# Graph network on one core: how many scattered writes GpSimd keeps in flight

## The chip, the cores and the metric

The kernel runs on one core of one Trainium2 chip, in one launch. The metric is device time in microseconds (us), from the start of the program to its end on the core. Below, PE is TensorE (its weight loads are PEld), DVE is VectorE, ACT is ScalarE, POOL is GpSimd, and SP is SyncE, which issues the large transfers.

## The reference

The program is a graph network over 3125 nodes with 256 features and 53125 edges. Four graph layers and four feed-forward layers alternate, each on the layer norm of `x` and each added to `x`. The two graph layers that matter here are the third and the fourth:

```
def _L2_gnn_ref(x, edge_row, edge_col, edge_val, weight_l, bias_l, weight_r, bias_r):
    h = x @ weight_l
    msgs = edge_val[:, None] * h[edge_col]
    agg = jax.ops.segment_sum(msgs, edge_row, num_segments=N)
    return agg + bias_l + x @ weight_r + bias_r

def gcn_conv(x, W, b, src, dst, num_nodes):          # twice in _L3_gnn_ref
    h = x @ W
    s, d = concatenate([src, loop]), concatenate([dst, loop])
    deg = segment_sum(ones, d)
    norm = dinv[s] * dinv[d]                          # dinv = deg ** -0.5
    return segment_sum(h[s] * norm[:, None], d) + b
```

Both are products with a sparse matrix of nodes by nodes: in the third layer its entry is the sum of the edge weights between two nodes, in the fourth the number of edges between them.

## The kernel before

Nodes lie in 26 tiles of 128, edges in `ET` = 416 columns of 128 (one edge to a partition). The program is a row of stages; each is a block with one instruction stream for each engine, and at the end of a block all engines meet at a barrier. Within a block engines wait for each other by semaphores.

The third and the fourth graph layer are computed as dense products. For that the kernel builds two matrices in device memory: `edge_weights` (float32) and `edge_counts` (bfloat16). SP clears both with large transfers. Then POOL puts the entries in: for each of the 416 columns of edges, one indirect DMA writes 128 single elements, each to the address in `share_cell` (or `cell`). The functions `place_weights` (its DMA is line 144) and `place_counts` (line 134) issue columns `lo` to `hi`, and the stages call them in pieces beside other work:

- `place_weights`: columns 0 to 160 in the first feed-forward layer (`layer0_ffn`; 20 of them ahead of 26 additions on POOL), 160 to 180 in `edge_softmax`, 180 to 416 in `weighted_sum` (line 1474), both in the second graph layer.
- `place_counts`: 0 to 20 in the routing of the second feed-forward layer, 12 to each of its 8 experts (20 to 116), 116 to 356 in `weighted_products` of the third graph layer (line 2581), 356 to 386 in the norm and gate ahead of the third feed-forward layer, and 386 to 416 in its routing.

Within a call the pace is set by two semaphores, called lanes. Column t raises lane t mod 2 by 16 when its DMA has landed. Ahead of column t POOL waits until lane t mod 2 has all that was issued on it earlier, so until column t - 2 has landed. At most two of these DMAs are in flight. Readers of the matrices wait on SP for the full count of both lanes.

Four stages matter for what follows.

`weighted_sum` makes the second graph layer's sums. For each of 416 tiles ACT builds a one-hot tile (lines 1500 and 1504), DVE multiplies rows by weights (line 1519), PE runs four matmuls (line 1484), and DVE adds the result to the sums (line 1533); each of these waits for the one before it through semaphores. SP loads the rows (104 transfers) and clears `edge_counts` (25). At the end PE transposes (line 1491) and DVE adds 25 tiles (line 1538). POOL adds a bias (line 1473) and then places columns 180 to 416.

`weighted_products` multiplies with `edge_weights`. SP loads 56 pieces of it into 6 buffers, each as soon as PE is through with the piece 6 before it (line 2569). For each piece PE runs 8 products, 16 records of matmuls in the profile (line 2594). After pieces 28 and 56 ACT copies 8 banks out (line 2608), each copy waiting for that bank's last product. POOL gathers four tiles (line 2579) and places columns 116 to 356. The stage that follows is `layer2_sums` (first matmul at line 2632).

`sum_edges` (first graph layer, L496 on POOL, L555 on PE, L569 on ACT, L671 on DVE) and `edge_scores` (second graph layer, L1187 on POOL, L1235 on PE, L1245 on ACT) gather 416 columns of rows with indirect DMAs of POOL. The change doesn't touch them.

## Time and profile before

| | |
|---|---|
| median of 3 runs | 4601.56 us (4599.88 to 4619.49) |
| profiled execution | 4601.56 us, of it 4599.8 us from the first to the last instruction |
| PE busy | 3306.7 us, 72% |
| DVE busy | 1956.1 us, 43% |
| ACT busy | 1198.3 us, 26% |
| POOL busy | 2015.7 us, 44% |

The device time and the span differ by 1.8 us, which lie around the first and the last instruction. Busy time is the time in which an engine executes. It doesn't count time in which an instruction waits for a semaphore, and a matmul's end is modelled, so that for PE the starts of instructions, and the time at which others see its results, are surer than its ends. Times in the text are us from the start of the span.

The stages follow each other: 44 to 668 is `sum_edges`, 709 to 1085 the first feed-forward layer, 1140 to 1863 `edge_scores`, 1881 to 2001 the softmax, 2005 to 2481 `weighted_sum`, 2483 to 2849 the second feed-forward layer, 2888 to 3321 `weighted_products`, 3323 to 3375 `layer2_sums`, and then the third feed-forward layer, the fourth graph layer and the fourth feed-forward layer.

### The profile page before, as it was taken

Reading aid. Unit: us, or ns where it says so; the run is one execution under the profiler, and the core shown is the slowest. Engines: PE = TensorE matmul, PEld = TensorE weight load, DVE = VectorE, ACT = ScalarE, POOL = GpSimd, SP = SyncE. Lnnn points to the kernel's source line nnn. Section 1 sums busy time; section 2 is a strip of 40 time slices with the busy share of each in tenths; the row PEclk is TensorE's granted clock in tenths of the full one; section 3 lists DMA queues with packets and bytes.
Section 4 is the critical chain, followed back from the end, with each engine's and each line's share of the span. In section 5 each row is a group of like instructions: output and inputs, shape, how many; then the busy total and the mean of one; then the engine's idle time right before and its main releaser. Section 6 shows DMA issues by size and latency. Waiting matters only on the chain. (4 is left out here: it accounts for less than half of the span.)

```text
span 4599.8 us, 50306 instructions
## 1 busy us (share of the span) xinstructions
PE 3306.7 (72%) x14651; PEld 2298.0 (50%) x14651; DVE 1956.1 (43%) x5106; ACT 1198.3 (26%) x3021; POOL 2015.7 (44%) x2028
## 2 busy tenths in 40 slices
PE   3888887177878888348833686798054968999796
PEld 2666665066444455136621454454043744448685
DVE  5554458403666667899833123100044443211201
ACT  2444441023222222148831111000021212103231
POOL 4666656710555555644464554345635421000121
PEclk8666668588888888669966798899576989998898
DMA  4444441002766667147711322543031234332112
GB/s 159 154 161 160 154 166 36 1 1 67 201 194 197 193 192 203 50 141 242 237 58 60 103 88 73 186 150 100 0 124 41 65 96 164 144 108 83 49 37 76
DMA packets 278411, 542.57 MB, mean 118 GB/s; under 512 B 61218, under 2 KB 187110, under 8 KB 277508
## 3 DMA queue, kind: packets, MB, share of 16 engines
q1 hardware_dynamic: 199876, 396.17, 25.5%
q0 software_dynamic: 78272, 143.18, 11.5%
q8 instruction: 130, 2.13, 0.2%
q14 instruction: 133, 1.09, 0.1%
HBM read 370.70 MB, written 168.47 MB: 117 GB/s over the span
## 5 line engine op out<-in xcount | busy, mean ns | idle before, releaser
L1235 PE MATMUL bank<-layer_gnn_h_nodes,layer_gnn_s_onehot_t 128*128 x1664 | 546.3, 456 | 105.1 <-issue 62.7
L144 POOL DMA_INDIRECT edge_weights<-shares,share_cell x416 | 460.2, 1106 | 269.6 <-DMA edge_weights<-shares,share_cell 158.2
L1187 POOL DMA_INDIRECT layer_gnn_s_rows<-gat_rows,src_cols x416 | 401.1, 964 | 370.5 <-DMA kept_rows<-layer_gnn_s_rows 209.7
L134 POOL DMA_INDIRECT edge_counts<-repeats,count_cell x416 | 419.8, 1009 | 270.7 <-DMA edge_counts<-repeats,count_cell 166.0
L496 POOL DMA_INDIRECT layer_gnn_sum_rows<-xn_rows,src_cols x416 | 423.9, 1019 | 199.9 <-issue 102.9
L1235 PEld LDWEIGHTS bank<-layer_gnn_h_nodes,layer_gnn_s_onehot_t 128*128 128x128 f32 x1664 | 316.4, 211 | 201.9 <-issue 127.8
L555 PE MATMUL bank<-layer_gnn_sum_onehot,layer_gnn_sum_rows 128*128 128x128 f32 x1664 | 370.9, 387 | 63.9 <-issue 46.5
L1484 PE MATMUL bank<-layer_gnn_w_onehot,layer_gnn_w_part 128*128 128x128 f32 x1664 | 293.8, 305 | 121.7 <-issue 67.8
L555 PEld LDWEIGHTS bank<-layer_gnn_sum_onehot,layer_gnn_sum_rows 128*128 128x128 f32 x1664 | 322.0, 282 | 116.7 <-issue 81.4
L1484 PEld LDWEIGHTS bank<-layer_gnn_w_onehot,layer_gnn_w_part 128*128 128x128 f32 x1664 | 226.0, 198 | 189.7 <-issue 96.9
L2594 PE MATMUL bank<-layer_gnn_b_weights,xn_nodes 128*128 128x400 f32 x768 | 261.2, 503 | 65.6 <-DMA layer_gnn_b_weights<-edge_weights 65.6
L1245 ACT ACTIVATE layer_gnn_s_enc<-bank 128x256 f32<-128x256 f32 x416 | 154.9, 384 | 584.6 <-PE bank L1228 341.5
L671 DVE TENSOR_TENSOR edge_sums_turned<-edge_sums_turned,bank 128x256 f32 x416 | 174.1, 419 | 301.9 <-remote 130.3
L1264 DVE TENSOR_TENSOR layer_gnn_s_mix<-bank,layer_gnn_s_enc 128x256 f32<-128x256 f32 x416 | 176.4, 424 | 255.3 <-PE bank L1235 136.2
L569 ACT ACTIVATE layer_gnn_sum_onehot<-layer_gnn_sum_dist,ones 128x128 f32<-128x128 f32 x416 | 167.3, 402 | 336.9 <-PE bank L555 145.7
L2594 PEld LDWEIGHTS bank<-layer_gnn_b_weights,xn_nodes 128*128 128x128 f32 x768 | 147.2, 192 | 179.2 <-DMA layer_gnn_b_weights<-edge_weights 66.0
L2987 PE MATMUL bank<-layer_gnn_gcn_sum_counts,layer_gnn_parts 128*128 128x512 bf16 x1050 | 229.9, 382 | 7.9 <-DVE layer_gnn_parts L2692 7.1
L1533 DVE TENSOR_TENSOR edge_sums_turned<-edge_sums_turned,bank 128x256 f32 x416 | 173.8, 418 | 118.5 <-remote 78.9
L2661 DVE TENSOR_TENSOR x_nodes<-x_nodes,bank 128x256 f32<-128x256 f32 x25 | 10.4, 421 | 470.0 <-DMA layer_gnn_sum_key_line<-key_bytes 438.9
L1504 ACT ACTIVATE layer_gnn_w_onehot<-layer_gnn_w_dist,ones 128x128 f32<-128x128 f32 x416 | 167.3, 402 | 108.8 <-remote 47.7
L1519 DVE TENSOR_TENSOR layer_gnn_w_part<-layer_gnn_w_rows,layer_gnn_alpha 128x256 f32<-128x256 f32 x416 | 177.7, 427 | 21.6 <-PE bank L1484 13.9
L1500 ACT ACTIVATE layer_gnn_w_dist<-iota_row,layer_gnn_w_minus_local 128x128 f32<-128x128 f32 x416 | 160.9, 387 | 63.2 <-DVE layer_gnn_w_minus_local L1509 63.2
(611 smaller groups left out, 5565.2 us busy)
## 6 DMA issues: line engine op xcount, KB each, us to landing
kept_rows<-layer_gnn_s_rows SPq DMA_DIRECT2D x104, 512.0 KB
layer_gnn_w_rows<-kept_rows SPq DMA_DIRECT2D x104, 512.0 KB
edge_weights<-layer_gnn_sum_zeros SPq DMA_DIRECT2D x56, 800.0 KB
layer_gnn_b_weights<-edge_weights SPq DMA_DIRECT2D x56, 800.0 KB
layer_gnn_gcn_sum_counts<-edge_counts SPq DMA_DIRECT2D x50, 896.0 KB, 4.4
layer_gnn_s_dst_across<-in_dst_row SPq DMA_DIRECT2D x104, 256.0 KB
edge_counts<-layer_gnn_w_no_edges SPq DMA_DIRECT2D x25, 896.0 KB
layer_ffn_e_w<-in_l1f_w SPq DMA_DIRECT2D x16, 1024.0 KB
```

Source lines behind the costliest of these rows:

```text
L134: nc.gpsimd.indirect_dma_start(g.counts, bass.IndirectOffsetOnAxis(ap=g.cell[:, t:t + 1].bitcast(U32), axis=0), g.repeats[:, t:t + 1], Non ...
L144: nc.gpsimd.indirect_dma_start(g.weights, bass.IndirectOffsetOnAxis(ap=g.share_cell[:, t:t + 1].bitcast(U32), axis=0), g.shares[:, t:t + 1 ...
L496: nc.gpsimd.indirect_dma_start(rows[:, t % U, :], None, table, bass.IndirectOffsetOnAxis(ap=g.srcc[:, t:t + 1].bitcast(U32), axis=0)).then ...
L555: last = nc.tensor.matmul(sums(t)[:, c * P:(c + 1) * P], rows[:, t % U, c * P:(c + 1) * P], onehot[:, t % 4, :], start=True, stop=True)
L671: nc.vector.tensor_tensor(g.acct[:, :, ds(b, P)], g.acct[:, :, ds(b, P)], sums(t).rearrange("p (c n) -> p c n", c=2), ALU.add).then_inc(ad ...
L1187: nc.gpsimd.indirect_dma_start(rows[:, t % U, :], None, htable, bass.IndirectOffsetOnAxis(ap=g.srcc[:, t:t + 1].bitcast(U32), axis=0)).the ...
L1235: last = nc.tensor.matmul(g.ps[4 + t % 4][:, 0:D + HEADS], onehot_t[:, t % 4, k, :], hflat[:, ds(w * AW + (k * AW + HEADS), D + HEADS)], s ...
L1264: nc.vector.tensor_tensor(mix[:, t % 4, :], g.ps[4 + t % 4][:, 0:D], enc[:, t % 4, :], ALU.mult).then_inc(mixed, 1)
L1484: last = nc.tensor.matmul(g.ps[t % 4][:, c * P:(c + 1) * P], part[:, t % 4, c * P:(c + 1) * P], onehot[:, t % 4, :], start=True, stop=True)
L1519: nc.vector.tensor_tensor(part[:, t % 4, :].rearrange("p (h d) -> p h d", d=HD), rows[:, t // Q % RG, t % Q, :].rearrange("p (h d) -> p h ...
L2594: last = nc.tensor.matmul(g.ps[4 * c + j][:, 0:w], rows, weights[:, i % S, j * w:(j + 1) * w], start=(s == 0), stop=(s == WT - 1))
L2987: last = nc.tensor.matmul(g.ps[b][:, :], parts[:, k, s * P:(s + 1) * P], counts[:, s % S, b * 512:(b + 1) * 512], start=(s == 0 and k == 0 ...
```

## The change

The two semaphores stay, but they no longer alternate by column. They stand for halves of a window of 64 columns: columns 0 to 31 raise the first, 32 to 63 the second, 64 to 95 the first again, and so on. POOL waits only ahead of every 32nd column from the 64th on, until the 32 columns that used the same semaphore last have landed. So between 33 and 64 columns may be in flight, and a wait comes once in 32 columns instead of at each. SP's two final waits get the counts that belong to the new split (7 groups of 32 on the first semaphore, 6 on the second).

```
 def place_counts(nc, g, pool, lo, hi):
 
     for t in range(lo, hi):
-        lane = g.counts_in[t % LANES]
-        if t >= LANES:
-            pool.wait_ge(lane, 16 * (t // LANES))
+        half = g.counts_in[t // 32 % 2]
+        if t % 32 == 0 and t >= 64:
+            pool.wait_ge(half, 16 * 32 * (t // 64))
         nc.gpsimd.indirect_dma_start(g.counts, bass.IndirectOffsetOnAxis(ap=g.cell[:, t:t + 1].bitcast(U32), axis=0),
-                                     g.repeats[:, t:t + 1], None).then_inc(lane, 16)
+                                     g.repeats[:, t:t + 1], None).then_inc(half, 16)
 
 
 def place_weights(nc, g, pool, lo, hi):
 
     for t in range(lo, hi):
-        lane = g.weights_in[t % LANES]
-        if t >= LANES:
-            pool.wait_ge(lane, 16 * (t // LANES))
+        half = g.weights_in[t // 32 % 2]
+        if t % 32 == 0 and t >= 64:
+            pool.wait_ge(half, 16 * 32 * (t // 64))
         nc.gpsimd.indirect_dma_start(g.weights, bass.IndirectOffsetOnAxis(ap=g.share_cell[:, t:t + 1].bitcast(U32), axis=0),
-                                     g.shares[:, t:t + 1], None).then_inc(lane, 16)
+                                     g.shares[:, t:t + 1], None).then_inc(half, 16)
@@ weighted_products, SP ahead of the loads of edge_weights
-            for lane in g.weights_in:
-                sp.wait_ge(lane, 16 * (ET // LANES))
+            sp.wait_ge(g.weights_in[0], 16 * 32 * (ET // 64 + 1))
+            sp.wait_ge(g.weights_in[1], 16 * 32 * (ET // 64))
@@ count_products, SP ahead of the loads of edge_counts
-            for lane in g.counts_in:
-                sp.wait_ge(lane, 16 * (ET // LANES))
+            sp.wait_ge(g.counts_in[0], 16 * 32 * (ET // 64 + 1))
+            sp.wait_ge(g.counts_in[1], 16 * 32 * (ET // 64))
```

No instruction changes its place on any engine; what changes is which of POOL's DMAs wait. In `weighted_sum` POOL's stream was this, with a wait on each of 236 DMAs:

```order
417 L1473 TENSOR_TENSOR x_nodes<-x_nodes,layer_gnn_bias 128x256 x25
418 L144 DMA edge_weights<-shares,share_cell 11468800x1 [waits weights_in0]
419 L144 DMA edge_weights<-shares,share_cell 11468800x1 [waits weights_in1]
420 L144 DMA edge_weights<-shares,share_cell 11468800x1 [waits weights_in0]
421 L144 DMA edge_weights<-shares,share_cell 11468800x1 [waits weights_in1]
```

Now it is this (the lines of the changed kernel lie one lower):

```order
248 L1472 TENSOR_TENSOR x_nodes<-x_nodes,layer_gnn_bias 128x256 x25
249 L143 DMA edge_weights<-shares,share_cell 11468800x1 x12
250 L143 DMA edge_weights<-shares,share_cell 11468800x1 [waits weights_in0]
251 L143 DMA edge_weights<-shares,share_cell 11468800x1 x31
252 L143 DMA edge_weights<-shares,share_cell 11468800x1 [waits weights_in1]
```

7 of the 236 wait. In `weighted_products`, after the gathers of line 2579, 8 of 240 wait instead of all:

```order
326 L2578 DMA layer_gnn_b_extra<-xn_rows,layer_gnn_b_idx 128x256 x3
327 L133 DMA edge_counts<-repeats,count_cell 11468800x1 x12
328 L133 DMA edge_counts<-repeats,count_cell 11468800x1 [waits counts_in0]
329 L133 DMA edge_counts<-repeats,count_cell 11468800x1 x31
330 L133 DMA edge_counts<-repeats,count_cell 11468800x1 [waits counts_in1]
```

## Rows read from the trace of the kernel before

**Rows 1.** The page's groups of L144 and L134: busy, mean, idle before.

```profile
L144 POOL DMA_INDIRECT edge_weights<-shares,share_cell x416 | 460.2, 1106 | 269.6 <-DMA edge_weights<-shares,share_cell 158.2
L134 POOL DMA_INDIRECT edge_counts<-repeats,count_cell x416 | 419.8, 1009 | 270.7 <-DMA edge_counts<-repeats,count_cell 166.0
```

**Rows 2.** Timeline of POOL: start, us, instruction [idle before <-releaser].

```profile
2911.87 0.96 POOL L134 DMA_INDIRECT edge_counts<-repeats,count_cell  x1 [4.03 <-DMA edge_counts<-repeats,count_cell]
2913.13 0.96 POOL L134 DMA_INDIRECT edge_counts<-repeats,count_cell  x1 [0.30 <-issue]
```

**Rows 3.** Windows, in `weighted_products`: busy us (x instructions) of each engine, clock, DMA.

```profile
core 0: us, PE busy (x) PEld busy (x) DVE busy (x) ACT busy (x) POOL busy (x), PEclk, DMA share, GB/s
2906.00:3179.00 273.00, 273.00 (x811) 154.41 (x810) 0.00 (x0) 4.03 (x8) 123.48 (x129) 1.00 0.49 161
3179.00:3210.00 31.00, 27.45 (x82) 15.20 (x80) 0.00 (x0) 0.00 (x0) 23.18 (x25) 0.98 0.02 1
3210.00:3321.00 111.00, 0.00 (x0) 0.00 (x0) 0.00 (x0) 4.04 (x8) 83.39 (x87) 0.50 0.02 0
```

**Rows 4.** Timeline of POOL and PE around the end of `weighted_products`.

```profile
3320.09 0.96 POOL L134 DMA_INDIRECT edge_counts<-repeats,count_cell  x1 [0.30 <-issue]
...
3323.21 1.94 PE L2632 MATMUL bank<-identity,xn_nodes 128*128 128x128 f32 x8 [116.76 <-issue]
```

**Rows 5.** Windows, in `weighted_sum`.

```profile
2000.00:2028.00 28.00, 12.51 (x63) 10.54 (x63) 25.40 (x36) 11.69 (x34) 22.98 (x27) 0.63 0.61 215
...
2100.00:2200.00 100.00, 87.98 (x511) 66.40 (x511) 89.73 (x256) 88.04 (x254) 42.97 (x44) 1.00 0.71 242
...
2340.00:2372.00 32.00, 5.46 (x20) 4.24 (x20) 3.79 (x10) 3.39 (x10) 24.17 (x25) 0.52 0.02 0
2372.00:2462.00 90.00, 8.63 (x30) 6.50 (x30) 5.75 (x15) 2.49 (x7) 65.85 (x69) 0.50 0.02 1
```

**Rows 6.** Timeline of DVE and POOL, end of `weighted_sum`.

```profile
2329.89 1.06 POOL L144 DMA_INDIRECT edge_weights<-shares,share_cell  x1 [0.67 <-DMA edge_weights<-shares,share_cell]
...
2340.02 0.42 DVE L1533 TENSOR_TENSOR edge_sums_turned<-edge_sums_turned,bank 128x256 f32 x1 [2.81 <-remote]
...
2361.75 0.42 DVE L1533 TENSOR_TENSOR edge_sums_turned<-edge_sums_turned,bank 128x256 f32 x1 [6.95 <-remote]
...
2383.45 0.42 DVE L1533 TENSOR_TENSOR edge_sums_turned<-edge_sums_turned,bank 128x256 f32 x1 [10.44 <-remote]
...
2461.55 0.96 POOL L144 DMA_INDIRECT edge_weights<-shares,share_cell  x1 [0.31 <-issue]
...
2472.95 7.80 DVE L1538 TENSOR_TENSOR x_nodes<-x_nodes,bank 128x256 f32<-128x256 f32 x21 [0.98 <-PE bank L1491]
```

**Rows 7.** Timeline of ACT, copies of `weighted_products`.

```profile
3054.02 0.50 ACT L2608 ACTIVATE edge_sums_turned<-bank 128x400 f32<-128x400 f32 x1 [0.17 <-PE bank L2594]
...
3214.34 0.50 ACT L2608 ACTIVATE edge_sums_turned<-bank 128x400 f32<-128x400 f32 x1 [157.79 <-DMA layer_gnn_sum_rows<-xn_rows,src_cols]
...
3247.23 0.51 ACT L2608 ACTIVATE edge_sums_turned<-bank 128x400 f32<-128x400 f32 x1 [5.09 <-DMA layer_gnn_sum_rows<-xn_rows,src_cols]
3252.84 0.50 ACT L2608 ACTIVATE edge_sums_turned<-bank 128x400 f32<-128x400 f32 x1 [5.10 <-DMA layer_gnn_sum_rows<-xn_rows,src_cols]
```

**Rows 8.** Waits, 44 to 668 and 1140 to 1863: us in total, times, longest.

```profile
DVE edge_sums_turned L671 <- remote: 130.3, 43, 5.6
POOL layer_gnn_sum_rows L496 <- issue: 102.9, 332, 0.8
...
ACT layer_gnn_s_enc L1245 <- remote: 82.1, 25, 7.4
```

**Rows 9.** DMA packets, 2028 to 2320 and 3210 to 3320.

```profile
DMA packets 20938, 70.87 MB, mean 243 GB/s; under 512 B 5932, under 2 KB 5932, under 8 KB 20899
...
DMA packets 2752, 0.03 MB, mean 0 GB/s; under 512 B 2752, under 2 KB 2752, under 8 KB 2752
```

**Rows 10.** Waits of POOL, 2510 to 2547, 3383 to 3441, 3444 to 3496.

```profile
POOL edge_counts L134 <- DMA edge_counts<-repeats,count_cell: 7.5, 3, 4.3
...
POOL edge_counts L134 <- DMA edge_counts<-repeats,count_cell: 14.2, 6, 4.1
...
POOL edge_counts L134 <- DMA edge_counts<-repeats,count_cell: 6.9, 3, 4.3
```

More of the change, by code:

```diff
@@ L21 @@
 LN_FIRST = 12
-LANES = 2
 BF16 = mybir.dt.bfloat16
@@ L64, in tensors @@
     g.counts = nc.dram_tensor("edge_counts", (SRC * CELLS, 1), BF16).ap()
-    g.counts_in = [nc.alloc_semaphore(f"counts_in{k}") for k in range(LANES)]
+    g.counts_in = [nc.alloc_semaphore(f"counts_in{k}") for k in range(2)]
     g.share_cell, g.shares = sb("share_cell", [P, ET], I32), sb("shares", [P, ET])
     g.weights = nc.dram_tensor("edge_weights", (CELLS * SRC, 1), F32).ap()
-    g.weights_in = [nc.alloc_semaphore(f"weights_in{k}") for k in range(LANES)]
+    g.weights_in = [nc.alloc_semaphore(f"weights_in{k}") for k in range(2)]
     g.ps = [stack.enter_context(nc.psum_tensor(f"bank{b}", [P, 512], F32)) for b in range(8)]
```

## The prediction

> **What bounds the kernel now.** I read the page's costliest groups first. The two placing functions issue 416 DMAs each, and their waits for landings come to 158.2 and 166.0 us [rows 1]. Without such a wait a DMA takes 0.96 us and the next follows 0.30 us later, a pace of 1.26 us [rows 2]; with one, 4.03 us may pass. That is what the change removes. Whether it matters is decided in the stages around the DMAs, so I took `weighted_products` and `weighted_sum` apart by windows and then looked at single instructions.
>
> In `weighted_products` POOL ends last. From 3210 to 3321 PE and DVE start nothing while POOL issues 87 more DMAs [rows 3]; the last begins at 3320.09, and PE's first matmul of the next stage at 3323.21, after 116.76 us of idle time [rows 4]. Up to 3179 POOL had placed only 129 columns in 273 us, 2.12 us each, because SP's loads (DMA share 0.49) slow the landings [rows 3]. So far the change looks good.
>
> `weighted_sum` tells another story. While POOL waits a lot, PE starts 511 matmuls in 100 us, 4 to a tile: 1.28 tiles per us, with POOL at 44 columns [rows 5]. The last real wait of POOL ends at 2329.89 [rows 6], for SP's loads are then over. From there POOL issues every 1.27 us without a break, and the other engines all but stop: 20 matmuls in 32 us, then 30 in 90 us [rows 5]. DVE's additions wait 2.81, 6.95 and 10.44 us for PE [rows 6], with no transfer to wait for (share 0.02). POOL starts its last DMA at 2461.55, and from 2472.95 on DVE does 21 tiles in 7.80 us [rows 6]. The same is seen in `weighted_products`: ACT's copies after piece 28, when POOL still waited, follow each other 0.17 us apart; after piece 56, when POOL no longer waits, they come 5.61 us apart [rows 7], though PE had started the last product before 3210 [rows 3].
>
> I read this so: when POOL issues indirect DMAs back to back for some tens of us, PE's work is completed towards the others at a small fraction of its rate. It is a hold on PE, since ACT's copies wait for nothing but PE's products. Its price in the full state is 2.8 us for a matmul: 11.2 us for a tile's four (DVE's idle 10.44 and its next instructions), 5.61 us for the two records of a bank. POOL's waits of 1 to 4 us keep the hold away. They were the brake.
>
> **The change, part by part.** The instructions stay where they are; 229 of 236 waits go in `weighted_sum` and 232 of 240 in `weighted_products`. The waits that remain ask for columns issued 33 or more ago, 42 us at 1.27 us each, against landings of some 5 us now; I cost them at nothing.
>
> (a) `weighted_sum`. By 2028 PE has done 63/4, 16 tiles [rows 5]. POOL's 236 DMAs at 1.265 us take 298.5 us and end at 2326. For the onset I take what the trace shows after 2330: about 9 tiles in the first 10 us and 5 in the next 32 us [rows 5, 6]. So at 2070 there are 30 tiles. Then a tile takes 11.2 us until the hold ends, 10.5 us after POOL's last DMA (2472.95 against 2462.5): (2336.5 - 2070)/11.2 is 24 tiles, 54 in all. The other 362 run at 1.28 per us, 283 us, to 2619, and the 25 final additions take 9 us: 2628. Now the last one ends at 2480.8, with a hold of its own. Cost: +147 us. The bounds: with no onset 10 tiles fewer by 2070, 8 us more; with one twice as long (42 us more at 1.28 tiles per us instead of 4 tiles) 39 us less; with no hold (below) it is a gain.
>
> (b) `weighted_products`. PE does 811/16, 50.7 pieces in 273 us, 5.39 us each [rows 3]. POOL starts placing at 2905.6 and ends 240 x 1.265 later, at 3209. For the onset I take 27 us at full rate, since PE still starts matmuls until 3206, 27 us after POOL's waits end. From 2902 to 2933 that is 5.8 pieces. Then 16 matmuls at 2.8 us make 44.8 us a piece; SP cannot load ahead beyond 6 buffers, so PE can't run away from its completions. Until 3219 that is 6.4 more, 12.2 in all. The other 43.8 take 236 us, to 3455, and the copies with them to 3457. Now the stage ends at 3321. Cost: +136 us. With no onset it is 24 us more (4.4 pieces), with one of 54 us 24 us less.
>
> (c) Where POOL closes a short stage its waits come off. In the first routing 7.5 us over 3 DMAs, in the norm and gate 14.2 over 6, in the second routing 6.9 over 3 [rows 10]; less 0.30 us each that stays, 6.6 + 12.4 + 6.0 = 25 us gained. 20 or 30 columns are too few for the full hold; if they do hold PE, this shrinks to nothing, so it is 0 to -25. I take -25.
>
> (d) `layer0_ffn`, the softmax and the experts wait little now, so they already carry what hold there is. I take 0, and 10 us either way.
>
> Sum against the profiled execution's span: 4599.8 + 147 + 136 - 25 = 4858; with the 1.8 us around it 4860. That execution's 4601.56 is also the median, so nothing is to be shifted.
>
> **The hold and other traffic.** All clear cases of the full hold come when SP's traffic is over, so it might need a quiet memory. Against it: in `sum_edges`, with zeros being cleared and rows gathered, DVE waits 43 times, 130.3 us in all, while POOL issues 332 of 416 gathers without a wait; there POOL's buffers make it wait for PE, which ends each burst. `edge_scores` shows 25 such waits on ACT [rows 8]. And in (a) and (b) a held PE asks for no more loads, so that the traffic stops anyway.
>
> The page "NOTIFIC — the notification-queue block" of the Trainium skill, section "Overflow: three behaviours, one of which stalls the engine", says that the block's internal pipeline holds back the producers of records when it is full. By that rule the most packets should hold most, and (a) and (b) would be held from their first us, by the bounds above 8 and 24 us more. The rows speak against it as the cause: 20938 packets in 292 us go without a hold, 2752 in 110 us with one [rows 9]. The other page that bears is "DMA: Bandwidth & Descriptors" of the Trainium skill, section "Anatomy of one DMA": the fixed part of some 2 us is mostly completion, not issue. By it more DMAs in flight cost nothing, which is the first rival below; the trace agrees as far as POOL's own pace goes, which stays 1.26 us.
>
> **Rivals.** First: the hold needs a quiet memory, and busy stages don't get it. Then all placing is over while loads still run. `weighted_sum`: POOL ends at 2326, the tiles (409 done by 2340 at the present rate) at 2345, the additions at 2354, 127 us less. `weighted_products` ends with PE at 3207 and ACT soon after, 3211, 110 us less. With (c): 4601.6 - 127 - 110 - 25 = 4340. For it: no full hold stands beside SP's loads. Against it: rows 8.
>
> Second: a weak hold, as in `sum_edges`, where a tile takes 624/416, 1.5 us, instead of 0.78. `weighted_sum`: 200 tiles in POOL's 298 us, 200 more at 1.28 per us, end at 2492, 11 us more. `weighted_products`: half the rate until 3209 makes 28 pieces, the other 28 take 151 us, to 3360, 39 us more. With (c): 4627. For it: rows 8 show this beside traffic. Against it: POOL there gets a break in each burst, and here it gets none.
>
> Third: nothing changes, because landings under traffic come at only one per 2.12 us however many are in flight. Then POOL would run 64 columns ahead and then wait for a half as before; the first 64 would still bring a hold. 4600 to 4650. Against it: `sum_edges` lands far larger gathers every 1.5 us.
>
> **How the numbers follow.** The forecast, full hold in both stages, 0.67; weak hold 0.13; none in traffic 0.15; nothing 0.05. The forecast's own range is 4760 to 4960: a longer onset gives back 39 and 24 us, none at all costs 8 and 24, (c) and (d) are worth 35, and what is left is for the rate of the hold, which I know from 13 tiles and 8 copies. For 8 in 10 the range must take in the weak hold and a half hold: 4600 to 4980. About 0.5% (23 us) is what a measurement can tell from no change. Faster by more than that: the 0.15 and 0.02 of others. Within it: 0.06, from the weak hold's lower half and the third rival. Slower: 0.77.
>
> **What would show it.** In `weighted_sum` of the changed kernel POOL's DMAs should stand 1.26 us apart from the first to the last and end near 2326, while DVE's additions come 11 us apart from about 2070 on and again at 0.78 us after 2337. In `weighted_products` PE should start some 16 matmuls in 45 us from 2935 to 3219, and the stage should end some 250 us after POOL's last DMA, where it now ends with it. I am wrong if PE keeps 500 matmuls in 100 us in the stretch where POOL doesn't wait; then time falls to the first rival's. A POOL that waits at the 32nd columns would show the third.

## The result: 7% slower, by a hold that the old waits had kept short

The changed kernel takes 4940.41 us (median of 4 runs, 4922.53 to 4948.92), the kernel before 4606.52 us beside it. The ratio is 1.073, with a 95% interval of 1.070 to 1.076: 334 us more, where 258 were forecast, and inside the range. The profiled execution took 4949.89 us, 348 more than that of before.

The changed kernel's page, busy times and the groups of the four lines that matter (two of PE's and the two placing lines; each is one lower than before). In a group the numbers are count, busy time, mean ns of one, the idle time before them, and what ended most of it:

```profile
PE 3369.0 (68%) x14651; PEld 2312.8 (47%) x14651; DVE 1980.0 (40%) x5106; ACT 1199.0 (24%) x3021; POOL 2019.2 (41%) x2028
...
L1483 PE MATMUL bank<-layer_gnn_w_onehot,layer_gnn_w_part 128*128 128x128 f32 x1664 | 308.6, 318 | 333.3 <-issue 262.0
L143 POOL DMA_INDIRECT edge_weights<-shares,share_cell x416 | 461.2, 1109 | 127.3 <-issue 127.3
L2593 PE MATMUL bank<-layer_gnn_b_weights,xn_nodes 128*128 128x400 f32 x768 | 317.7, 553 | 281.3 <-issue 212.7
...
L133 POOL DMA_INDIRECT edge_counts<-repeats,count_cell x416 | 423.4, 1018 | 126.3 <-issue 126.3
```

POOL's waits are all gone: against [rows 1] the 158.2 and 166.0 us behind a DMA are no longer there, and what is left before each DMA is 0.30 us of issue. PE, with the same number of instructions, now stands idle 333.3 us before its matmuls of `weighted_sum` and 281.3 before those of `weighted_products`, put down to "issue": it waits for nothing that the profile shows.

Windows of the changed kernel in `weighted_sum`, which begins at 2016.35 (busy time and count of PE, PEld, DVE, ACT, POOL, then granted clock, DMA share, GB/s):

```profile
2016.00:2041.00 25.00, 11.40 (x62) 9.26 (x63) 22.62 (x33) 12.91 (x38) 24.19 (x28) 0.70 0.75 262
2041.00:2051.00 10.00, 5.00 (x28) 3.79 (x27) 3.92 (x11) 3.45 (x10) 7.56 (x9) 0.86 0.36 107
2051.00:2366.00 315.00, 35.85 (x120) 27.87 (x120) 23.06 (x61) 21.14 (x62) 223.50 (x227) 0.50 0.10 20
2366.00:2386.00 20.00, 14.52 (x74) 13.29 (x75) 13.98 (x40) 13.59 (x41) 0.00 (x0) 0.67 0.44 152
2386.00:2486.00 100.00, 89.02 (x514) 67.91 (x514) 90.55 (x256) 88.09 (x254) 0.00 (x0) 0.98 0.71 242
```

POOL places from 2039.2 on. In the 315 us from 2051 PE starts 120 matmuls, 30 tiles, 10.5 us each, at a granted clock of 0.50 (1.2 GHz); once released it does 514 in 100 us, the rate of [rows 5]. The same in `weighted_products`, which begins at 3094.86 and places from 3112.7:

```profile
3105.00:3143.00 38.00, 33.39 (x95) 18.78 (x96) 0.00 (x0) 0.00 (x0) 26.99 (x28) 0.89 0.61 214
3143.00:3445.00 302.00, 90.77 (x112) 31.63 (x111) 0.00 (x0) 0.00 (x0) 212.99 (x216) 0.51 0.08 19
3445.00:3455.00 10.00, 8.54 (x14) 4.03 (x14) 0.00 (x0) 0.00 (x0) 0.00 (x0) 0.53 0.70 247
3455.00:3555.00 100.00, 100.00 (x299) 56.59 (x298) 0.00 (x0) 4.03 (x8) 0.00 (x0) 1.00 0.45 148
```

112 matmuls in 302 us make 7 pieces of 43.1 us, where [rows 3] had 811 in 273 us. The transfers stop with PE, share 0.08, because SP loads only into buffers that PE has left.

The stages that changed, in us, from one first instruction to the next; all others together come to -5:

| stage | before | after | difference | forecast |
|---|---|---|---|---|
| `layer0_ffn` | 381.7 | 405.3 | +23.6 | 0 |
| `weighted_sum` | 477.9 | 651.7 | +173.8 | +147 |
| first routing | 39.8 | 32.5 | -7.3 | -6.6 |
| experts, second feed-forward layer | 338.5 | 365.9 | +27.4 | 0 |
| `weighted_products` | 435.4 | 588.8 | +153.4 | +136 |
| norm and gate | 66.7 | 54.8 | -11.9 | -12.4 |
| second routing | 71.7 | 65.7 | -6.0 | -6.0 |

Among the others `edge_scores` is 11.6 us shorter and the fourth graph layer 11.0 us longer. The change touches neither. `edge_scores` lies between 711 and 755 us in the runs below. `layer0_ffn` and these experts vary too: in the kernel before and the nine runs below that leave them as they were, they take 380 to 395 and 325 to 349 us. The changed kernel's 405.3 and 365.9 lie outside, but only some 10 and 17 us beyond the longest. The 350.8 us of the fourth graph layer came once more in the twelve runs below, whose other eleven have 338 to 341; I have no cause for it.

### The profile page after: what moved, and what is told of

Read it like the earlier page. It is cut to its first block and busy times, and to the rows that moved or that the text cites. A ratio compares the mean times of both kernels' runs of the same rounds, so it can differ in the third digit from the quotient of the medians.

```text
span 4948.1 us, 50306 instructions
## 1 busy us (share of the span) xinstructions
PE 3369.0 (68%) x14651; PEld 2312.8 (47%) x14651; DVE 1980.0 (40%) x5106; ACT 1199.0 (24%) x3021; POOL 2019.2 (41%) x2028
## 5 line engine op out<-in xcount | busy, mean ns | idle before, releaser
L1483 PE MATMUL bank<-layer_gnn_w_onehot,layer_gnn_w_part 128*128 128x128 f32 x1664 | 308.6, 318 | 333.3 <-issue 262.0
L2593 PE MATMUL bank<-layer_gnn_b_weights,xn_nodes 128*128 128x400 f32 x768 | 317.7, 553 | 281.3 <-issue 212.7
L1483 PEld LDWEIGHTS bank<-layer_gnn_w_onehot,layer_gnn_w_part 128*128 128x128 f32 x1664 | 239.2, 210 | 402.9 <-issue 288.6
L2593 PEld LDWEIGHTS bank<-layer_gnn_b_weights,xn_nodes 128*128 128x128 f32 x768 | 158.7, 207 | 439.8 <-issue 277.7
L2660 DVE TENSOR_TENSOR x_nodes<-x_nodes,bank 128x256 f32<-128x256 f32 x25 | 10.5, 422 | 620.3 <-PE bank L2645 620.3
L850 PE MATMUL bank<-edge_sums_turned,layer_ffn_l_w 128*128 128x256 f32 x416 | 110.5, 420 | 115.4 <-issue 68.3
```

What stands on the lines that cost most here:

```text
L1483: last = nc.tensor.matmul(g.ps[t % 4][:, c * P:(c + 1) * P], part[:, t % 4, c * P:(c + 1) * P], onehot[:, t % 4, :], start=True, stop=True)
L2593: last = nc.tensor.matmul(g.ps[4 * c + j][:, 0:w], rows, weights[:, i % S, j * w:(j + 1) * w], start=(s == 0), stop=(s == WT - 1))
```

## The experiments

The theory: POOL's indirect DMAs, when they follow each other faster than something can take them, hold PE, and the old waits slowed POOL enough. The rivals: DMAs without a wait for landings hold PE at any pace; a POOL that is always busy does it; the elements or their landings do it. All runs start from the kernel before, not from the changed one, so that only the named stages differ. Stage lengths are given as in the table, to be read against its column "before".

### The two stages alone

`place_weights` and `place_counts` get an argument that drops the wait; only the calls in `weighted_sum` and `weighted_products` use it.

```
-def place_counts(nc, g, pool, lo, hi):
+def place_counts(nc, g, pool, lo, hi, brake=True):
-        if t >= LANES:
+        if t >= LANES and brake:
@@ weighted_sum, and in the same way weighted_products
-            place_weights(nc, g, pool, PLACED[1], ET)
+            place_weights(nc, g, pool, PLACED[1], ET, False)
```

> The kernel before, with POOL's waits for landings taken out in weighted_sum and weighted_products alone (236 and 240 DMAs without any wait); the other calls keep their two lanes. Theory (POOL's unbroken issue of indirect DMAs holds PE): both stages become as long as in the changed kernel, 174 and 153 us more, 4600 + 327 = about 4925 us, with layer0_ffn and the experts as before. Rival (the changed kernel's loss comes from what the pieces in the other stages do to these two): under 4850 us.

Measured: 4946.37 us, ratio 1.066 (1.061 to 1.072) to the 4644.41 us of the kernel before beside it. That kernel's median is between 4606 and 4645 us in the comparisons of this text, so ratios are surer than differences. `weighted_sum` takes 652.9 us and `weighted_products` 593.8, as in the changed kernel (651.7 and 588.8), and `layer0_ffn` 384.5 and the experts 344.6, near before. So each of the two stages' loss comes from its own waits. Since the other two stages are shorter here than in the changed kernel, what that one loses in them isn't carried over from these two; its size is unsure by the spread given above.

### Three paces, no waits

After each DMA of the two stages POOL clears a spare tile, of 256, 512 or 1024 bfloat16 to a partition. Nothing waits for a landing.

```
@@ place_counts and place_weights, after the indirect DMA
+        if spacer:
+            tile, spaced = spacer
+            if t > lo:
+                pool.wait_ge(spaced, t - lo)
+            nc.gpsimd.memset(tile, 0.0).then_inc(spaced, 1)
```

> As the kernel without waits in the two stages, but after each of these DMAs POOL clears a spare tile of 256 bfloat16 to a partition, about 0.3 us by the clears of the profile, so that DMAs follow each other at about 1.5 us. No wait for a landing. Theory (the rate of DMAs decides, and the rate from which PE is held lies somewhere between one per 1.27 us and one per 2.12 us): no forecast of the side; without a hold the two stages end with POOL, 2028 + 236 x 1.5 = 2382 and 2906 + 240 x 1.5 = 3266, 99 and 55 us earlier than before, 4450 us; with the full hold for POOL's whole time it is over 4950 us. I take it to be held. Rival (DMAs that don't wait for landings hold PE at any rate): over 5000 us.

> The same with 512 bfloat16 to a partition, about 0.55 us, a pace of some 1.7 us. Theory (rate): if no hold, POOL ends the stages at 2429 and 3314, 52 and 7 us earlier than before, 4541 us; a weak hold would cost nothing here, because POOL ends last anyway. Rival (missing waits hold PE at any rate, or any POOL that is always busy does): held from 2070 on, 5050 us or more.

> The same with 1024 bfloat16 to a partition, about 1.0 us, a pace of some 2.15 us, as slow as POOL issues under SP's loads before. Theory (rate): no hold; POOL ends the stages at 2535 and 3422, 54 and 101 us later than before, 4755 us; PE keeps some 500 matmuls in 100 us while POOL issues. Rival (missing waits, or a POOL that is never idle, hold PE): a tile takes 11 us until POOL is done; 2814 and 3642, together some 5260 us.

Measured (the clears take 0.33, 0.54 and 0.97 us, so DMAs begin 1.46, 1.67 and 2.10 us apart):

| clear | time, us | ratio (95%) | `weighted_sum` | `weighted_products` |
|---|---|---|---|---|
| 256 | 4577.55 | 0.987 (0.982 to 0.992) | 507.8 | 372.6 |
| 512 | 4579.40 | 0.988 (0.983 to 0.994) | 441.5 | 421.2 |
| 1024 | 4775.61 | 1.029 (1.024 to 1.035) | 543.1 | 523.2 |

Windows with the 512 clears, one in each stage:

```profile
2100.00:2150.00 50.00, 44.67 (x256) 34.41 (x255) 45.24 (x128) 44.18 (x128) 45.19 (x60) 0.97 0.75 240
...
3050.00:3100.00 50.00, 50.00 (x150) 28.31 (x149) 0.00 (x0) 0.38 (x1) 44.54 (x60) 1.00 0.49 151
```

Windows with the 256 clears, the same two stages:

```profile
2100.00:2200.00 100.00, 71.93 (x315) 60.78 (x313) 58.48 (x156) 54.28 (x157) 88.97 (x134) 0.66 0.49 152
3050.00:3150.00 100.00, 100.00 (x300) 56.54 (x299) 0.00 (x0) 4.02 (x8) 86.37 (x134) 1.00 0.51 156
```

At 1.67 us PE keeps its full rate in both stages, 256 and 150 matmuls in 50 us, though no DMA waits and POOL is busy 90% of the time, more than ever. That ends the first two rivals, which asked for 5050 us and more here and some 5260 at 2.10 us. With 0.19 us more between the starts of two DMAs the full hold is gone: at 1.46 us `weighted_products` has none, and `weighted_sum` a partial one, 315 matmuls in 100 us instead of 511. I had taken the 1.46 us to be held in full and to cost over 4950 us; that was wrong. What remains of the stages' lengths at 1.67 and 2.10 us is POOL's own time, and in `weighted_sum` another 20 us: POOL's last DMA begins at 2444.63 at 1.67 us and the next stage at 2464.40, with all engines idle for 18 us of it. In `weighted_products` the two lie 3 us apart. I have no cause for the 20.

### What in the DMA does it

Each DMA of the two stages writes only the 16 first of its 128 elements, without waits, as in the first run. The kernel leaves out 7 of 8 entries of these columns, so its results are not the program's.

```
+        n = P if brake else 16
-        ... bass.IndirectOffsetOnAxis(ap=g.cell[:, t:t + 1].bitcast(U32), axis=0), g.repeats[:, t:t + 1], None)
+        ... bass.IndirectOffsetOnAxis(ap=g.cell[0:n, t:t + 1].bitcast(U32), axis=0), g.repeats[0:n, t:t + 1], None)
```

> No waits for landings in weighted_sum and weighted_products, as in the first run, but each of their DMAs writes only 16 elements instead of 128, so 7 of 8 entries of the matrices from these columns are left out. Theory one (the hold grows with the elements that POOL makes descriptors for and the chip writes): no hold, weighted_sum ends with PE some 350 us after its start and weighted_products some 315, together 4350 us. Theory two (each DMA counts, by its issue and its end, whatever its size): PE is held as before for as long as POOL issues; if POOL needs as long for 16 elements as for 128, that is the first run's 653 and 594 us, about 4950 in all, and if it issues faster, the hold lasts shorter but is no weaker.

One run: 4910.47 us. The stages take 652.5 and 598.7 us, as with 128 elements (652.9 and 593.8). A window in `weighted_sum`:

```profile
2200.00:2300.00 100.00, 10.74 (x36) 8.35 (x36) 6.81 (x18) 6.23 (x18) 69.11 (x72) 0.50 0.07 20
```

PE starts 36 matmuls in 100 us, as with 128 elements. It is each DMA that counts, not its elements. POOL now issues in 0.84 us, so every 1.14 us, but only for the first 100 DMAs. After them it is slowed itself, to 1.40 us a DMA in `weighted_products`.

In the next kernel, with the 512 clears, ACT issues 240 direct DMAs of 128 small elements in `weighted_products`, ahead of its copies (direct: with plain addresses, where POOL's take theirs from a table).

```
+            for t in range(240):
+                nc.scalar.dma_start(g.landed[t * P:(t + 1) * P, :], g.repeats[:, t:t + 1]).then_inc(direct, 16)
             for h in range(2):
                 for b in range(8):
```

> The kernel with 512-element clears between POOL's DMAs, where PE isn't held, plus 240 direct DMAs that ACT issues without waits in weighted_products, each 128 elements of 2 bytes out of 128 partitions, the shape of what POOL scatters. Theory one (the landing of many small elements and their completions holds PE): in weighted_products PE falls below its 150 matmuls in 50 us while these are issued, to about 18 in the full hold. Theory two (only the DMAs that POOL makes itself do it): PE keeps 150 in 50 us; ACT's copies for piece 28 wait for nothing else, so the stage stays at 421 us, and the time near 4580.

One run: 4647.46 us; `weighted_products` takes 536.4 us instead of 421.2. The windows show two different stretches:

```profile
2900.00:2950.00 50.00, 50.00 (x150) 28.29 (x149) 0.00 (x0) 0.00 (x0) 45.03 (x61) 1.00 0.99 144
2950.00:3000.00 50.00, 48.42 (x143) 26.66 (x143) 0.00 (x0) 0.00 (x0) 45.09 (x60) 1.00 1.03 149
3000.00:3050.00 50.00, 44.48 (x132) 24.37 (x131) 0.00 (x0) 0.00 (x0) 45.10 (x60) 1.00 1.00 141
3050.00:3100.00 50.00, 0.73 (x3) 0.09 (x1) 0.00 (x0) 0.00 (x0) 28.57 (x38) 0.53 0.72 44
```

Up to 3050 PE does 150, 143 and 132 matmuls in 50 us, nowhere near the 18 of the hold, while the DMA engines are full. Then it stops altogether, and that is my kernel's fault: ACT needs 381 us to issue the 240 DMAs, its copies for piece 28 come behind them at 3217.83, and PE's banks aren't free before. So this run shows only that 150 us of such landings, together with POOL's at 1.67 us, don't bring the hold; it says nothing on more of them.

### Who is held, and how

DVE, idle in `weighted_products`, clears single columns from PE's 8th piece on: 40 without a signal, then 40 chained by a semaphore.

```
+            dve.wait_ge(used, 8)
+            for k in range(40):
+                nc.vector.memset(probe[:, k:k + 1], 0.0)
+            for k in range(40):
+                nc.vector.memset(probe[:, 40 + k:41 + k], 0.0).then_inc(probed, 1)
+                dve.wait_ge(probed, k + 1)
```

> As the first run (no waits in the two stages), and DVE, idle in weighted_products, clears single columns from PE's 8th piece on, deep in the hold: 40 clears that signal nothing, then 40 that each raise a semaphore and wait for it. If only PE is held, both kinds take what a small clear takes, under 0.2 us each. If semaphore events are held on every engine, the first 40 run freely and the second 40 follow each other 1.4 us or more apart. If every instruction is held, both kinds come 1.4 us apart, and PE slows down further. The time is that of the first run.

One run: 4909.27 us. The timeline of DVE (start, duration, engine, line, instruction, shapes, count, and in brackets the idle time before it and what ended it; L2619 are the clears without a signal, L2621 the chained ones), and the windows before and beside it:

```profile
3299.35 0.26 DVE L2619 MEMSET layer_gnn_b_probe<- 128x1 f32 x8 [251.96 <-DMA layer_gnn_sum_rows<-xn_rows,src_cols]
3299.95 0.43 DVE L2619 MEMSET layer_gnn_b_probe<- 128x1 f32 x14 [0.34 <-issue]
3301.35 0.06 DVE L2619 MEMSET layer_gnn_b_probe<- 128x1 f32 x1 [0.97 <-issue]
3303.45 0.06 DVE L2619 MEMSET layer_gnn_b_probe<- 128x1 f32 x1 [2.04 <-issue]
3304.85 0.06 DVE L2619 MEMSET layer_gnn_b_probe<- 128x1 f32 x1 [1.34 <-issue]
...
3376.98 0.06 DVE L2621 MEMSET layer_gnn_b_probe<- 128x1 f32 x1 [1.34 <-DVE layer_gnn_b_probe L2621]
```

```profile
3200.00:3299.00 99.00, 29.53 (x36) 10.08 (x35) 0.00 (x0) 0.00 (x0) 73.92 (x78) 0.50 0.07 17
...
3326.00:3390.00 64.00, 18.97 (x23) 6.62 (x23) 2.36 (x40) 0.00 (x0) 30.80 (x30) 0.50 0.05 13
```

The first 22 clears run at once, 0.03 us apart. From the 23rd on most come 1.40 us apart (1.34 idle and 0.06 busy; a few 0.70 or 2.10), although they signal and wait for nothing. The chained ones have the same 1.40. So the hold isn't PE's alone: DVE may run some 22 instructions ahead, then each instruction costs 1.40 us. PE's own lead wasn't measured, and ACT wasn't probed. PE isn't slowed further by DVE's (36 matmuls in 99 us, then 23 in 64, 2.8 us each with its weight load), so the 1.40 us holds for each of the two engines by itself; I had expected PE to slow down. A pair of weight load and matmul is two instructions: that would make the 2.8 us a matmul of the prediction.

The page "NOTIFIC — the notification-queue block" of the Trainium skill, section "Overflow: three behaviours, one of which stalls the engine", says of the block's internal pipeline that it holds its producers rather than lose a record. An engine that stops after 22 instructions and goes on at a fixed rate has that form. In the prediction I put this rule aside by counting packets; that count says nothing of the records of instructions. No run here shows which queue it is; the count of POOL's instructions alone isn't what fills it, since POOL with its clears issues more of them than without.

One rival stays untested, and it bears on what the loss means. Each run on record, those behind the medians too, comes with a span and a granted clock of its own, so none is known to have run unrecorded. If the hold is on the records of instructions and not on the instructions, part or all of it is a price of recording. An execution of both kernels without any record would settle it; there is none here.

### Bursts

With the 512 clears moved: 16 DMAs and then 16 clears in `weighted_sum`, 60 and 60 in `weighted_products`.

```
-            nc.gpsimd.memset(tile, 0.0).then_inc(spaced, 1)
+            first = t - (t - lo) % 60          # 16 in place_weights
+            if t - first == 59 or t == hi - 1:
+                for k in range(first, t + 1):
+                    if k > lo:
+                        pool.wait_ge(spaced, k - lo)
+                    nc.gpsimd.memset(tile, 0.0).then_inc(spaced, 1)
```

> No waits for landings in the two stages, and the 512-element clears stand not after each DMA but in a row after a burst: in weighted_sum 16 DMAs back to back (20 us) and then 16 clears (9 us), in weighted_products 60 DMAs (76 us) and then 60 clears (35 us). The mean pace is the same in both, some 1.85 us a DMA, slower than the 1.67 us that held nothing. Theory one (a queue that fills for some 27 to 40 us before anyone is held, and empties in 10 us of pause): weighted_sum free of holds, its end POOL's, 457 to 480 us after its start; weighted_products held for 59 of each 111 us, 10.9 pieces in a burst and its pause, 528 us long; together 4680. Theory two (the mean rate over a hundred us decides): both free, weighted_products 462 us, together 4614. If the 20 us bursts already hold PE, weighted_sum goes over 500 us.

One run: 4782.28 us. Windows in `weighted_products`, cut where PE's rate changes (the first burst begins at 2992), and before them one burst of `weighted_sum`:

```profile
2054.80:2074.90 20.10, 7.95 (x41) 6.19 (x41) 6.64 (x19) 6.27 (x19) 15.48 (x16) 0.73 0.38 121
...
2992.00:3021.00 29.00, 26.75 (x79) 14.70 (x77) 0.00 (x0) 0.00 (x0) 22.01 (x23) 0.99 0.54 186
3021.00:3065.00 44.00, 12.89 (x16) 4.51 (x16) 0.00 (x0) 0.00 (x0) 33.51 (x35) 0.53 0.08 19
3065.00:3078.00 13.00, 4.75 (x7) 2.22 (x8) 0.00 (x0) 0.00 (x0) 11.46 (x21) 0.50 0.05 9
3078.00:3098.00 20.00, 20.00 (x56) 11.12 (x55) 0.00 (x0) 0.00 (x0) 18.04 (x35) 0.92 0.58 200
3098.00:3130.00 32.00, 32.00 (x97) 18.12 (x96) 0.00 (x0) 0.00 (x0) 24.95 (x30) 1.00 0.41 129
3130.00:3175.00 45.00, 15.53 (x27) 5.86 (x25) 0.00 (x0) 0.00 (x0) 33.01 (x35) 0.60 0.08 19
```

PE in `weighted_products` is free for some 30 us, held for the rest of the burst, and free again about 10 us behind the burst's last DMA (3066.5). The stage takes 524.1 us, where 528 followed from the theory of a queue that fills and empties, and 462 from the mean rate. A mean of 1.85 us a DMA doesn't help if it is made of bursts. In `weighted_sum` I was wrong: 569.7 us instead of 457 to 480. Its 20 us bursts already hold PE. The burst from 2054.8 to 2074.9 shows 41 matmuls instead of some 103 (20.1 us at 5.1). There PE, DVE and ACT together issue far more instructions than PE alone in `weighted_products`, and in the changed kernel the hold begins within 12 us.

### The edge at 1.40 us

Clears of 128 elements, 0.22 us, in the two stages; else as with the larger ones.

> No waits for landings in the two stages, with a clear of 128 elements after each DMA (some 0.2 us), so that DMAs follow each other at about 1.34 us: slower than the 1.265 of the changed kernel, faster than the 1.40 us at which the runs show everything held. Theory one (a POOL DMA takes 1.40 us of a shared path; below that the rest piles up, 0.135 us a DMA at 1.265 and 0.06 us at 1.34, and PE in weighted_products is held once some 3.3 us have piled up): PE is free for 55 DMAs, 74 us, instead of 31 us, then fully held until about 14 us after POOL's last DMA; weighted_products 540 to 545 us, and POOL is never slowed to 1.40 us itself. weighted_sum about 647, since it is held from the start. In all 4878. Theory two (the hold only weakens with the pace, there is no edge at 1.40 us): weighted_products between 373 (its length at 1.46 us) and 594 with PE at some even fraction of its rate from early on, without a free stretch of 74 us.

One run: 4863.12 us, `weighted_products` 541.8, `weighted_sum` 619.5. POOL's pace is 1.35 us. Windows of `weighted_products`, which places from 3062.1 on:

```profile
3056.00:3104.00 48.00, 44.45 (x125) 24.85 (x125) 0.00 (x0) 0.00 (x0) 40.61 (x67) 0.92 0.55 197
3104.00:3300.00 196.00, 111.08 (x145) 39.00 (x145) 0.00 (x0) 0.00 (x0) 164.99 (x279) 0.55 0.13 38
3300.00:3396.00 96.00, 55.65 (x76) 20.49 (x77) 0.00 (x0) 0.00 (x0) 81.10 (x139) 0.57 0.15 43
...
3406.00:3506.00 100.00, 100.00 (x299) 56.54 (x299) 0.00 (x0) 4.02 (x8) 0.00 (x0) 1.00 0.48 155
```

The stage's length is the one of theory one, but not for its reasons. From POOL's first DMA PE is free for 42 us, longer than the 30 of the changed kernel and shorter than the 74 forecast. PE is then held at 7.4 matmuls in 10 us, twice the 3.7 of the full hold (112 in 302 us). And POOL starts its 240 DMAs from 3062.1 to 3395.7, a mean of 1.40 us, where its own pace was 1.35: from about the 55th on single DMAs come some 0.7 us late. I had said that it wouldn't be slowed. So with PE alone at work the hold is full at 1.27 us, half at 1.35 and gone at 1.46. No pace between was run, so that its edge lies at 1.40 us is likely and not shown.

### A version that beats both

Clears of 512 elements between the DMAs of `layer0_ffn` and `weighted_sum`, of 256 in `weighted_products` and `layer2_sums`, and the columns spread so that POOL ends with PE. The waits for landings are dropped in `weighted_sum` and `weighted_products` alone. The comments in this cut are mine.

```
-PLACED = (160, 180)
-COUNTED = (20, 116, 356, 386)
+PLACED = (165, 185, 210)                 # gat_features takes 165 to 185
+COUNTED = (20, 116, 322, 350, 370, 380)  # layer2_sums takes 322 to 350, the third layer's experts 380 to 416
```

> A version that is meant to beat both: POOL's DMAs are spaced by clears of 512 (layer0_ffn and weighted_sum, 1.67 us apart) or 256 elements (weighted_products and layer2_sums, 1.46 us apart), and columns are moved so that POOL ends with PE. Weights: 165 in layer0_ffn, 20 in gat_features, 25 in the softmax, 206 in weighted_sum. Counts: 20 in the first routing, 12 per expert, 206 in weighted_products, 28 in layer2_sums, 20 in the norm and gate, 10 in the second routing, and 36 among the experts behind it. By the theory that the rate of POOL's DMAs decides: layer0_ffn 60 us shorter, weighted_sum 390 instead of 478, weighted_products 330 instead of 435, the short stages 15 less: 4600 - 60 - 88 - 105 - 15 = about 4330 us. If the hold in layer0_ffn has another cause, 4390.

> The spread version once more, with other numbers: clears of 256 elements in layer0_ffn (1.46 us apart), where POOL ended 75 us after PE; no counts among the experts of the third feed-forward layer, where POOL's gathers and scatters already follow each other at 1.28 us, but 16 instead of 12 for each expert of the second, and 24 in the norm and gate and 10 in the routing behind it. By the rate theory: layer0_ffn 311 to about 270 us, the experts 318 to 279, the second layer's experts up to 10 us more and the norm and gate 5: 4328 - 41 - 39 + 15 = about 4260 us. If 1.46 us is too fast in layer0_ffn (PE held as at that pace in weighted_sum), its gain goes and the time is about 4300.

> The spread version with the better half of each of the two before: clears of 256 elements in layer0_ffn, 12 counts per expert again (the 16 lengthened that stage from 331 to 368 us), and the 32 counts that this frees put as 4 more each in weighted_products and layer2_sums, 2 and 2 in the norm and gate and the routing, and 20 after every second tile among the experts of the third feed-forward layer. Rate theory: 37 us less in the second layer's experts, 5 more in the gate and routing, up to 15 more in the third layer's experts: 4313 - 37 + 15 = about 4291 us.

| version | time, us | ratio (95%) | expected, us |
|---|---|---|---|
| first | 4328.11 | 0.938 (0.932 to 0.943) | 4330 |
| second | 4313.41 | 0.934 (0.931 to 0.937) | 4260 |
| third | 4286.73 | 0.928 (0.922 to 0.933) | 4291 |

The first gained where the theory said: `layer0_ffn` 310.7, `weighted_sum` 395.0, `weighted_products` 327.8. Its experts of the third feed-forward layer lost 39 us (318.1 for 279.1), because 36 more DMAs there made POOL's stream unbroken at 1.28 us. The second took these away and cleared 256 elements in `layer0_ffn` (281.9), but its 16 counts per expert made the second layer's experts 368.1 us, 37.5 more than in the first version (330.6), where I had allowed 10. The third joins the better halves (12 counts per expert, `COUNTED` 20, 116, 326, 358, 384, 396; the second had 20, 148, 354, 382, 406, 416). Windows of the third in `layer0_ffn`, `weighted_sum` and `weighted_products`:

```profile
760.00:860.00 100.00, 100.00 (x464) 88.00 (x463) 99.81 (x169) 33.49 (x74) 87.14 (x134) 1.00 0.02 1
1990.00:2090.00 100.00, 89.14 (x508) 68.65 (x508) 90.29 (x254) 88.00 (x255) 90.11 (x120) 0.97 0.74 241
2800.00:2900.00 100.00, 100.00 (x300) 56.54 (x299) 0.00 (x0) 4.03 (x8) 86.64 (x135) 1.00 0.50 155
```

PE runs at its full rate in each while POOL places 67, 60 and 68 columns in 100 us. In `layer0_ffn` that is a DMA per 1.49 us beside a DVE that is busy all the time; so what still held `weighted_sum` at 1.46 us isn't that several engines work, and it may be how many instructions they start (464 matmuls, 169 of DVE and 74 of ACT in 100 us here, 508, 254 and 255 there). That is argued, not tested. The third is 7.2% faster than the kernel before.

## The forecast against the runs, step by step

**The mechanism** is confirmed in its main step: the waits were a brake, POOL's unbroken issue is what holds PE, and it is told apart from missing waits, a busy POOL and the size of the DMAs. I had called it a hold on PE; the probe shows that DVE is held too, each instruction by 1.40 us. What stands behind it stays open.

**(a) `weighted_sum`, +147, measured +173.8.** POOL's start (23 us into the stage) and the held rate are as forecast: 30 tiles in 315 us, 10.5 us each against 11.2. By 2366 some 52.5 tiles are done (210 matmuls), against 54. The term that was mis-sized is the hold's end. I had put it 10.5 us after POOL's last DMA, as in [rows 6], that is at 2348 in this run's times. It came at about 2366:

```profile
2342.98 0.96 POOL L143 DMA_INDIRECT edge_weights<-shares,share_cell  x1 [0.30 <-issue]
```

```profile
2353.84 0.42 DVE L1532 TENSOR_TENSOR edge_sums_turned<-edge_sums_turned,bank 128x256 f32 x1 [9.74 <-remote]
...
2365.74 0.42 DVE L1532 TENSOR_TENSOR edge_sums_turned<-edge_sums_turned,bank 128x256 f32 x1 [11.14 <-remote]
...
2369.98 0.42 DVE L1532 TENSOR_TENSOR edge_sums_turned<-edge_sums_turned,bank 128x256 f32 x1 [3.48 <-remote]
2370.32 0.42 DVE L1518 TENSOR_TENSOR layer_gnn_w_part<-layer_gnn_w_rows,layer_gnn_alpha 128x256 f32<-128x256 f32 x1
```

The timeline of POOL and then of DVE: the last DMA begins at 2342.98, DVE's long waits go on until 2369.98. That is 18 us of the 27. The first 20 us after it, in which PE starts 74 matmuls instead of 103 at a granted clock of 0.67, cost some 6 more (29 matmuls at 5.1 per us), the missing tiles 1.

**(b) `weighted_products`, +136, measured +153.4.** The onset (30 us after POOL's first DMA, 27 forecast), 6.0 pieces by then (5.8) and 43.1 us a piece (44.8) hold. For the onset there was luck in it: I read the 27 us from PE's last start at 3206, but by then PE had started all its 896 matmuls, so the rows gave no more than a lower bound of its starts. The end of the hold is again the step that missed: forecast 10 us after a last DMA at POOL's full pace, which is 3426 here, measured 3445, 19 us later. From its 200th DMA on POOL itself is slowed, to 1.40 us (its timeline, where [rows 2] had 1.26):

```profile
3419.08 1.09 POOL L133 DMA_INDIRECT edge_counts<-repeats,count_cell  x1 [0.30 <-issue]
3420.48 1.09 POOL L133 DMA_INDIRECT edge_counts<-repeats,count_cell  x1 [0.30 <-issue]
```

One rule covers these ends: the hold lasts until every DMA of the unbroken row has had 1.40 us from the first one on. `weighted_sum`: 2039.2 + 236 x 1.40 = 2370, and 2369.98 is measured. `weighted_products`: 3112.7 + 240 x 1.40 = 3449; PE speeds up from 3445 and is at full rate by 3455. The kernel before: 101 DMAs from 2331.2 on make 2472.6, and [rows 6] show 2472.95. I should have seen it in a place that I took to be free, the start of `layer2_sums`. 112 DMAs from 3177.1 on make 3334. PE begins at 3323.21 [rows 4], and DVE's first addition comes 11 us later, at 3334 (timeline of the kernel before), where it is 2.8 to 5.4 us in all other runs. PE's own starts aren't slowed there: 46 matmuls, where the others have 18 before that addition.

```profile
3334.04 0.42 DVE L2661 TENSOR_TENSOR x_nodes<-x_nodes,bank 128x256 f32<-128x256 f32 x1 [438.89 <-DMA layer_gnn_sum_key_line<-key_bytes]
```

With 16 elements and a pace of 1.14 us it is the same: 3050.8 + 240 x 1.40 = 3387, and PE's rate rises between 3385 and 3391. At 1.35 us it gives 3062.1 + 240 x 1.40 = 3398, and PE is at full rate from 3400. The bursts of 60 give 2991.9 + 84 = 3076 and 3102.4 + 84 = 3186, and PE speeds up at 3077 and at 3186.5. The rule was found after these runs, not ahead of them.

**(c) The three short stages, -25, measured -25.2.** This step hit in each of its three parts.

**(d) `layer0_ffn` and the experts, 0, measured +23.6 and +27.4.** This step failed, by more than the spread of these stages, if not by all of the 51 us. I argued that they wait little and so carry their hold already. But the few waits they have, of some 1.25 us, are pauses, and without them the hold comes earlier. Windows of `layer0_ffn` up to 800, first of the kernel before, then of the changed one:

```profile
709.00:800.00 91.00, 63.18 (x252) 48.25 (x253) 81.76 (x217) 20.74 (x43) 67.42 (x77) 0.77 0.14 46
```

```profile
708.00:800.00 92.00, 42.49 (x141) 29.12 (x141) 70.05 (x181) 12.97 (x27) 74.96 (x82) 0.64 0.15 45
```

POOL issues 5 instructions more and PE starts 141 matmuls instead of 252. In the experts the 12 counts join POOL's own gathers and scatters to one row. That the few waits were what kept these stages faster is read from the two traces; no run puts them back alone. The first run, which leaves these stages as they were, has 384.5 and 344.6 us.

The misses add up: 27 in (a), 17 in (b) and 51 in (d), less 5 in the other stages, are 90, the difference between 348 and 258 in the profiled executions.

**The rivals.** A quiet memory isn't needed: in the changed kernel the hold begins at 2041, right behind a stretch with a DMA share of 0.75, and at 1.46 us the partial hold of `weighted_sum` stands beside a share of 0.49. The weak hold would have shown 4627. POOL never waited at a 32nd column. The page "DMA: Bandwidth & Descriptors" of the Trainium skill, section "Anatomy of one DMA", puts most of a DMA's fixed cost into its completion. By that, more DMAs in flight should cost nothing; for POOL's own pace of 1.27 us that holds up to some 200 DMAs, for the other engines it doesn't.

**Packets.** Their number as such isn't the cause: at 1.67 us PE kept nearly its rate beside ACT's DMAs, with 10626 packets in 150 us. POOL's own packets can't be told apart from its DMAs: 32 go with each, for 16 elements (2400 for 75 DMAs) as for 128 ([rows 9], 2752 for 87).

## What to carry to other kernels

A wait that looks useless, because its engine is off the critical path, may be what paces that engine; before it is taken out, look in the same trace for a stretch in which the wait is already satisfied, and see what the other engines do there. Here such a stretch gave the loss per matmul; the end of the hold that I took from it was 14 to 18 us too early, since the row of DMAs in it was shorter. In this kernel POOL's indirect DMAs want at least 1.46 us between starts, 1.67 in a stage like `weighted_sum`, and evenly spaced. A small clear on POOL does that, where a wait for a landing may cost 4 us under load, and then columns can be moved to wherever POOL has time. First make sure that the hold is there in executions that nothing records.

## What the runs showed of the hardware

- A hold ends when each DMA of POOL's unbroken row has had 1.40 us from the first one on, whether POOL issues them every 1.14 us (16 elements), 1.27 or 1.35 us (128). It looks as if the row were worked off at that rate and the excess piled up. After some 200 DMAs at 1.27 us or 100 at 1.14 us, 27 or 26 us of excess, POOL itself is slowed to 1.40 us. At 1.35 us it is slowed now and then from about the 55th on, with under 3 us of excess, which a pile alone doesn't explain.
- With PE alone at work the hold sets in 21, 30 and 42 us after the first DMA at 1.14, 1.27 and 1.35 us.
- While the full hold lasts, an instruction costs DVE 1.40 us, once it has used up some 22 instructions of lead, and a matmul with its weight load costs PE 2.8. The profile shows no wait for it: PE's groups say "issue", and others wait for "remote".
- At 1.46 us PE alone runs free; in `weighted_sum`, beside DVE and ACT, it still loses two fifths of its rate (315 matmuls in 100 us instead of 511), and at 1.67 us nothing.
- What the shared path is stays open. Neither the elements, nor packets as such, nor the count of POOL's instructions fill it; what is left is something that comes with each of POOL's own DMAs. Whether an unrecorded execution is held at all stays open too.
